# Layer 2 of a four-layer graph network: W_out applied on edge rows, and a node pass with folded weights and nothing on GpSimd

## The diff under test

- In the message pass each group of four rows of running sums is also transposed on TensorE, copied out by ScalarE, multiplied by `Wo`, and written by VectorE with `bo` added; this is what GpSimd scatters. `agg` is filled with `bo` in place of zeros, and the carry is taken with `bo` subtracted.
- The node pass adds `agg` and `x` directly. Its transpose of the sums, its copy and its product with `Wo` are gone.
- The gain of ln1 is multiplied into `W1` (`wg`), its bias goes through `W1` into `b1`. The residual `h` is accumulated in PSUM by a product of the same transposed rows with `wh`, a diagonal of the gain with the mean over the outputs taken off. `W2` and `b2` have the mean over the outputs taken off as well, so ln2 needs no mean: VectorE multiplies by the inverse deviation and `ln2_g` in one instruction per tile (`gained`).
- ln1's scaling moves from VectorE to ScalarE, ln2's from ScalarE to VectorE; `x + ln2_b` moves from GpSimd to VectorE. The other five GpSimd additions and products are gone.
- The node pass has other lags (the last stage 13 in place of 16, the store 16 in place of 19), and two PSUM banks for `ps_v` and `ps_h` in place of one.

The diff, cut to its core (of removed lines only some are shown; they stand in the kernel above):

```diff
             def _(pe):
-                nc.tensor.matmul(ps_c[:], self.carry_f[:], ro[:, XR - 1, G - 1, 0:D], start=True, stop=True).then_inc(summed, 1)
+                pe.wait_ge(bared, 1)
+                nc.tensor.matmul(ps_c[:], self.carry_f[:], bare[:], start=True, stop=True).then_inc(summed, 1)
...
+                nc.vector.tensor_tensor(bare[:], last, bias[:], ALU.subtract).then_inc(bared, 1)
...
-                            load_rows(sp, agg[:, nodes, :], zero[:], filled)
+                            load_rows(sp, agg[:, nodes, :], blank[:], filled)
...
+                    dve.wait_ge(weights, 16 * len(W))
                     if fill:
-                        V.memset(zero[:], 0.0).then_inc(fills, 1)
-                    dve.wait_ge(weights, 16 * len(W))
+                        V.tensor_copy(blank[:], over_tiles(bo[:], Z)).then_inc(fills, 1)
...
+    def message_pass(self, keep, S, F, H, dst):
         with ExitStack() as ctx:
             sb = lambda name, shape, dt=F32: self.sb(ctx, pre + name, shape, dt)
+            ro, o, msg = sb("ro", [P, XR, G, D]), sb("o", [P, XR, G, D]), sb("msg", [P, ER, G, D])
+            fT, wo, bo = sb("fT", [128, 2, G, P]), sb("wo", [D, D]), sb("bo", [P, D])
             inv, weight = sb("inv", [P, XR, G, H]), sb("weight", [P, XR, G, H])
             pcols = sb("pcols", [P, XR, G], I32)
+            inverted, weighted, made, summed, copied, go, blank, loaded, turned, ev, mm, out = (self.sem(pre + n) for n in (
+                "inverted", "weighted", "made", "summed", "copied", "go", "blank", "loaded", "turned", "ev", "mm", "out"))
             put = [self.sem(pre + f"put{k}") for k in range(XR)]
             with ExitStack() as c2:
+                ps_f, ps_o = ([self.ps(c2, pre + f"{n}{k}", [128, G, 128]) for k in range(2)] for n in ("ps_f", "ps_o"))
                 block = c2.enter_context(nc.Block())
+                @block.sync
+                def _(sp):
+                    sp.dma_start(wo[:], self.a["L2_gnn_Wo"]).then_inc(loaded, 16)
+                    sp.dma_start(bo[:], rows_of(self.a["L2_gnn_bo"], P)).then_inc(loaded, 16)
+                @block.tensor
+                def _(pe):
+                    def turn(st):
+                        st.ready(pe, summed, G)
+                        st.freed(pe, ev, 2)
+                        for k in range(G):
+                            i = nc.tensor.transpose(ps_f[st.slot(2)][:, k, 0:P], ro[:, st.slot(XR), k, :], self.ident[0:P, 0:P])
+                        i.then_inc(turned, 1)
+                    def product(st):
+                        st.ready(pe, ev)
+                        st.freed(pe, out, 2)
+                        for k in range(G):
+                            i = nc.tensor.matmul(ps_o[st.slot(2)][0:P, k, :], fT[:, st.slot(2), k, :], wo[:], start=True, stop=True)
+                        i.then_inc(mm, 1)
+                    pe.wait_ge(loaded, 32)
+                    pipeline(pe, ESTEPS, EU, [(1, product), (0, turn)])
+                @block.scalar
+                def _(act):
+                    def evac(st):
+                        st.ready(act, turned)
+                        st.freed(act, mm, 2)
+                        nc.scalar.copy(fT[:, st.slot(2)], ps_f[st.slot(2)][:, :, 0:P]).then_inc(ev, 1)
+                    pipeline(act, ESTEPS, EU, [(0, evac)])
 
                 @block.vector
                 def _(dve):
                     V = nc.vector
-                    V.memset(ro[:, XR - 1, G - 1, 0:D], 0.0).then_inc(blank, 1)
+                    V.memset(ro[:, XR - 1, G - 1, :], 0.0).then_inc(blank, 1)
                     dve.wait_ge(blank, 1)
+                    dve.wait_ge(loaded, 32)
+                    def put_out(st):
+                        st.ready(dve, mm)
+                        st.sent(dve, put, 16 * G)
+                        V.tensor_tensor(o[:, st.slot(XR)], ps_o[st.slot(2)][0:P], over_tiles(bo[:]), ALU.add).then_inc(out, 1)
 
                     def invert(st):
                         st.freed(dve, made, XR)
@@ -1119,18 +1152,25 @@
                                         weight[:, st.slot(XR)].unsqueeze(3).to_broadcast([P, G, H, D // H]), ALU.mult).then_inc(made, 1)
 
                     def add(st):
+                        slot = st.slot(XR)
                         st.ready(dve, made)
-                        self.running_sum(dve, st, ro, msg, st.slot(ER), put, summed)
+                        st.freed(dve, turned, XR)
+                        for k in range(G):
+                            before = ro[:, slot, k - 1, :] if k else ro[:, (slot - 1) % XR, G - 1, :]
+                            if k or st.has(1):
+                                dve.wait_ge(summed, st.j * G + k)
+                            V.scalar_tensor_tensor(out=ro[:, slot, k, :], in0=before, scalar=self.in_row[:, bass.ds(st.j * G + k, 1)],
+                                                   in1=msg[:, st.slot(ER), k, :], op0=ALU.mult, op1=ALU.add).then_inc(summed, 1)
 
                     columns = lambda st: self.columns(dve, st, [(pcols, self.put_i)], put, 16 * G, copied)
-                    pipeline(dve, ESTEPS, EU, [(2, columns), (4, add), (3, make), (1, weigh), (0, invert)])
+                    pipeline(dve, ESTEPS, EU, [(6, put_out), (6, columns), (4, add), (3, make), (1, weigh), (0, invert)])
 
                 @block.gpsimd
                 def _(pool):
-                    pipeline(pool, ESTEPS, EU, [(0, lambda st: self.scatter(pool, st, pcols, ro, dst, put, copied, go, [(summed, G)]))])
+                    pipeline(pool, ESTEPS, EU, [(0, lambda st: self.scatter(pool, st, pcols, o, dst, put, copied, go, [(out, 1)]))])
                     for k in range(XR):
                         pool.wait_ge(put[k], 16 * G * (ESTEPS // XR))
-            self.carry_fix(l, ro, dst, width)
+            self.carry_fix(2, o[:, XR - 1, G - 1, :], bo, dst)
 
@@ -1795,98 +1835,89 @@
 
     def nodes_transformer(self):
...
+            w1, w2 = (self.sb(ctx, pre + n, shape) for n, shape in (("w1", [D, F * D]), ("w2", [D, F, D])))
+            wg, wh = self.sb(ctx, pre + "wg", [D, F * D]), self.sb(ctx, pre + "wh", [D, D])
+            rows, b1 = self.sb(ctx, pre + "rows", [P, 4, D]), self.sb(ctx, pre + "b1", [D, F])
+            cols, red, red_p = self.sb(ctx, pre + "cols", [D, 2]), self.sb(ctx, pre + "red", [D, F]), self.sb(ctx, pre + "red_p", [P, 1])
+            hT, hid = sb("hT", 2, 128, P), self.sb(ctx, pre + "hid", [128, 2, F, G, P])
+            n1, z = sb("n1", 2), sb("z", 2)
+            t, v, wv = (sb(n, MR) for n in ("t", "v", "wv"))
...
-            ps_t, ps_h, ps_o, ps_v = (self.ps(ctx, pre + n, [128, G, 128]) for n in ("ps_t", "ps_h", "ps_o", "ps_v"))
+            ps_h, ps_v = ([self.ps(ctx, pre + f"{n}{k}", [128, G, 128]) for k in range(2)] for n in ("ps_h", "ps_v"))
...
+            loaded, own, shifted, ready, tsum, trh, evh, f1, relu, f2, vsum, side3, wsum, go = (self.sem(pre + n) for n in (
+                "loaded", "own", "shifted", "ready", "tsum", "trh", "evh", "f1", "relu", "f2", "vsum", "side3", "wsum", "go"))
+            ln1, ln2, ln3 = LayerNorm(self, ctx, pre + "ln1"), LayerNorm(self, ctx, pre + "ln2", on_vector=True), LayerNorm(self, ctx, pre + "ln3")
+            vecs = ("ln1_b", "b2", "ln2_g", "ln2_b")
+            consts = [(w1[:], a["L2_gnn_W1"]), (w2[:], a["L2_gnn_W2"].rearrange("(f i) o -> i f o", f=F))]
...
+            columns = [(b1[:], a["L2_gnn_b1"].rearrange("(f i) -> i f", f=F)),
+                       (cols[:, 0:1], a["L2_gnn_ln1_g"].rearrange("(d a) -> d a", a=1)), (cols[:, 1:2], a["L2_gnn_ln1_b"].rearrange("(d a) -> d a", a=1))]
+            n_const = 16 * (len(consts) + len(columns))
+            row = lambda n: rows[:, vecs.index(n), :]
...
             @block.sync
             def _(sp):
-                pipeline(sp, NSTEPS, R, [(0, lambda st: load(sp, st, [(tr, 1), (side, 1), (side3, 1)])),
...
+                pipeline(sp, NSTEPS, R, [(0, lambda st: load(sp, st, [(tsum, 1), (side3, 1)])), (16, lambda st: store(sp, st, o, ln3))])
...
             @block.tensor
             def _(pe):
...
+                mm, kw = nc.tensor.matmul, dict(skip_group_check=True)
+                def turn(st):
+                    st.ready(pe, ln1.scaled)
+                    st.freed(pe, evh, 2)
...
+                        i = nc.tensor.transpose(ps_h[st.slot(2)][:, k, 0:P], n1[:, st.slot(2), k, :], self.ident[0:P, 0:P])
+                    i.then_inc(trh, 1)
+                def up(st):
+                    st.ready(pe, evh)
+                    st.freed(pe, vsum, 2)
...
+                        mm(ps_v[st.slot(2)][0:P, k, :], hT[:, st.slot(2), k, :], wh[:], start=(k == 0), stop=False, **kw)
...
+                        mm(ps_f[f][:], wg[:, f * D:f * D + D], hT[:, st.slot(2)], start=True, stop=True).then_inc(f1, 1)
...
                 def down(st):
...
+                            i = mm(ps_v[st.slot(2)][0:P, k, :], hid[:, st.slot(2), f, k, :], w2[:, f, :],
```

(122 more changed lines are left out.)

51 lines of the change are left out of this document (1 added, 50 removed).

## What the kernel has to compute

```python
agg = jax.ops.segment_sum(messages, tgt, num_segments=n).reshape(n, HID)
out = agg @ Wo + bo
h = _layer_norm(x + out, ln1_g, ln1_b)
ff = jax.nn.relu(h @ W1 + b1) @ W2 + b2          # 128 -> 512 -> 128
return _layer_norm(h + ff, ln2_g, ln2_b)
# and outside:
x = _layernorm(x + _L2_gnn_ref(x, ...), axis=-1)
```

## The kernel as it stood

| what | value |
|---|---|
| median of 3 runs | 4905.65 us (4899.45 to 4926.9) |
| profiled execution: own time, span | 4911.12 us, 4909.0 us |
| busy over the span | TensorE 3607.8, VectorE 3334.7, GpSimd 3238.3, ScalarE 2625.7 us |
| message pass, stretch 2500 to 2600 us: busy | GpSimd 79.90, VectorE 40.26, TensorE 0.00 us; granted clock 0.50 |
| node pass, stretch 3500 to 3700 us: busy | TensorE 197.20, VectorE 189.15, GpSimd 178.64, ScalarE 165.59 us; granted clock 1.00 |

### Its profile

One profiled execution on the slowest core, in us unless ns is written; L12 is line 12 of the kernel. 1 busy time (PEld: TensorE's weight loads), 2 busy tenths in 40 slices (PEclk: granted clock), 3 DMA queues, 4 the chain that ended last, 5 costly groups with the idle time before them and its releaser, 6 DMA issues. The chain is left out here.

```text
span 4909.0 us, 88557 instructions
## 1 busy us (share of the span) xinstructions
PE 3607.8 (73%) x18570; PEld 2632.3 (54%) x18570; DVE 3334.7 (68%) x13964; ACT 2625.7 (53%) x7429; POOL 3238.3 (66%) x2636
## 2 busy tenths in 40 slices
PE   5777747866999766388600099999995888975997
PEld 4666646645777644266400077777773556652443
DVE  5777777765777676265644289888994555668875
ACT  4776655764888743122200058878885666651222
POOL 6888824774444277666367589888884777752655
PEclk9998879987999977699855599999997988887998
DMA  5666634545666565222111223323322555541332
GB/s 136 187 183 179 178 92 127 148 115 141 198 189 191 165 177 157 63 72 69 36 26 31 69 68 89 85 79 88 88 63 68 142 149 147 156 114 51 95 84 67
DMA packets 400319, 559.73 MB, mean 114 GB/s; under 512 B 167571, under 2 KB 184169, under 8 KB 399880
## 3 DMA queue, kind: packets, MB, share of 16 engines
q1 hardware_dynamic: 236716, 439.21, 30.5%
q0 software_dynamic: 161040, 115.30, 10.4%
q10 hardware_dynamic: 2124, 0.98, 0.1%
HBM read 285.65 MB, written 283.18 MB: 116 GB/s over the span
## 5 line engine op out<-in xcount | busy, mean ns | idle before, releaser
L712 POOL DMA_INDIRECT e_xs<-x_after,e_ixs x600 | 732.8, 1221 | 501.5 <-DVE e_ixs L492 303.7
L502 POOL DMA_INDIRECT x_after<-m_u_o,m_pcols x400 | 477.6, 1194 | 336.0 <-issue 329.5
L502 POOL DMA_INDIRECT out_x<-m_u_o,m_pcols x200 | 238.9, 1194 | 276.8 <-issue 180.7
L1869 PE MATMUL n_ps_v<-n_w,n_hid 128*125 128x128 f32 x3200 | 380.8, 278 | 15.1 <-DVE n_v L1968 11.2
L1869 PEld LDWEIGHTS n_ps_v<-n_w,n_hid 128*125 128x125 f32 x3200 | 361.8, 190 | 32.3 <-DVE n_v L1968 12.6
L1895 ACT ACTIVATE n_hid<-n_ps_f,n_b 128x500 f32<-128x500 f32 x400 | 271.0, 678 | 181.6 <-PE n_ps_f L1862 178.8
L1862 PE MATMUL n_ps_f<-n_hT,n_w 128*128 128x500 f32 x800 | 353.5, 585 | 0.0
L2115 ACT ACTIVATE e_lone_o<-e_lone_o,e_lone_lnnb,e_lone_lnrs 125x128 f32<-125x128 f32 x800 | 326.5, 480 | 0.0
L502 POOL DMA_INDIRECT agg<-m_ro,m_pcols x200 | 240.9, 1205 | 125.6 <-DVE m_pcols L492 65.6
L805 ACT COPY e_xsT<-e_ps_s 128x500 f32<-128x500 f32 x200 | 112.7, 563 | 392.4 <-PE e_ps_s L741 364.3
L712 POOL DMA_INDIRECT e_xs<-in_x,e_ixs x200 | 250.3, 1252 | 65.8 <-issue 58.6
(11 more groups left out here) (412 smaller groups left out, 11633.6 us busy)
## 6 DMA issues: line engine op xcount, KB each, us to landing
e_lone_x<-x_after SPq DMA_DIRECT2D x200, 224.0 KB
xd_rows<-e_xd SPq DMA_DIRECT2D x150, 224.0 KB
m_x<-xd_rows SPq DMA_DIRECT2D x150, 224.0 KB
e_lone_x<-in_x SPq DMA_DIRECT2D x100, 224.0 KB
agg<-e_zero SPq DMA_DIRECT2D x50, 448.0 KB
x_after<-e_lone_x SPq DMA_DIRECT2D x100, 224.0 KB
sums<-m_ro SPq DMA_DIRECT2D x100, 224.0 KB
y_rows<-m_u_o SPq DMA_DIRECT2D x100, 224.0 KB
```

Source lines behind the costliest of these rows:

```text
L502: self.nc.gpsimd.indirect_dma_start(dst, bass.IndirectOffsetOnAxis(cols[:, slot, k:k + 1], 0), ro[:, slot, k, :], None, bounds_check=N_NOD ...
L712: nc.gpsimd.indirect_dma_start(rows[:, slot, k, :], None, x_in, bass.IndirectOffsetOnAxis(ix[:, slot, k:k + 1], 0)).then_inc(got[slot], 16)
L1869: i = nc.tensor.matmul(ps_v[0:P, k, :], hid[:, st.slot(2), f, k, :], w2[:, f, :], start=(f == 0), stop=(f == F - 1), skip_group_check=True)
```

## A guess before measuring

TensorE was taken to bound the node pass, GpSimd's issues the message pass. 4906 - 11 - 10 - 4 + 7 = 4888 us; up to 43 us more, weighed at a quarter, gave 4878 us, range 4845 to 4900.

## On the chip

The edit hardly moved the run time (-0.31%).

Over 20 runs each, the changed kernel took 4888.85 us (median, 4879.98 to 4917.46) and the kernel before 4904.61 us (4897.21 to 4926.9): a ratio of 0.9969, 95% interval 0.9957 to 0.9981, or by that ratio 15 us less (9 to 21). The profiled execution of the changed kernel took 4880.93 us, its span 4879.2 us.

A forecast was written before the change was run, and what follows sets the result against it.

The forecast's parts named there:

- One group of transposes gone, worth nothing: Node pass: removing one group, 0.43 us on TensorE, only leaves it idle before the down product; step stays about 8.75 us.
- a quarter's weight to the wait being partly hidden: Node pass: if the relu wait is partly hidden, up to 43 us more come off; weighed at a quarter.
- The chance of 0.52 for more than 0.5% faster: Whole kernel: faster by over 0.5% 0.52, within 0.5% 0.40, slower 0.08.
- Hiccups gone, 11 us, thanks to the second PSUM bank: Node pass steps: a second ps_v bank removes TensorE's waits for VectorE to empty the single one, 0.11 x 99, 11 us gained.
- GpSimd's additions weren't the bound: Node pass: GpSimd's additions take nearly as long as the step but do not set its pace; TensorE does.
- VectorE needs about 7.5 us per step once GpSimd's additions are gone: Node pass: VectorE, no longer slowed by GpSimd's additions, should need about 7.5 us per step.
- Start of the pass 10 us shorter: Node pass fill, 33.4 us before: two iterations fewer and no GpSimd, less about 4 us of folding, gain 10 us.
- its end 4 us shorter: Node pass end: the shorter drain gains 4 us.
- Message pass 6 us longer: Message pass: stays bound by GpSimd's issues; loading Wo and a later first scatter cost about 6 us once.
- Its rival for a slower kernel: Message pass: the longer chain holds back scatters by 1 us a step, 50 us, giving 4930 us; chance of slower 0.08.
- The fill of `agg` with `bo`, put at 1 us: Filling `agg` with `bo` in place of zeros costs 1 us.

## Looking back

### Why the prediction was right in its direction and sum, and where its steps missed

**The main cause.** The change takes work from every engine in the node pass, and the pass hardly gets shorter, because one wait sets its step (four tiles of rows, from one down product, the hidden layer times `W2`, to the next): TensorE can't start the down product before ScalarE has put the last relu through, and that relu ends 0.93 us after the last up product (rows times `W1`) has been issued. Before, two groups of transposes (0.43 us each) filled this gap; the change removed one, and TensorE now idles there in each of the 100 steps. The undisturbed step is 8.75 us before and 8.76 after. Two runs show that the wait sets it: with the product by `wh`, the same instructions, moved from in front of the up products to behind them, so that it fills the gap, the step fell to 8.15 us and the changed kernel from about 4889 to 4831.11 us; with the transposes run twice, so that TensorE had the removed work back, the pass took 870.3 us against 870.4. The little that was gained came from elsewhere: 12.0 us at the start of the pass and 10.6 in its steps, which before were now and then disturbed, less 10.7 lost in the message pass.

The trace of before shows it too, in its last steps, where the transposes of the sums had already ended and the down product was the first to wait:

```profile
3644.31 3.76 PE L1869 MATMUL n_ps_v<-n_w,n_hid 128*125 128x128 f32 x32
...
3652.14 0.59 PE L1834 MATMUL n_ps_t<-ident,n_s 125*128 125x125 f32 x4
3652.57 0.59 PE L1834 MATMUL n_ps_h<-ident,n_h 125*128 125x125 f32 x4
3653.07 3.76 PE L1869 MATMUL n_ps_v<-n_w,n_hid 128*125 128x128 f32 x32
...
3660.89 0.59 PE L1834 MATMUL n_ps_h<-ident,n_h 125*128 125x125 f32 x4
3661.82 3.76 PE L1869 MATMUL n_ps_v<-n_w,n_hid 128*125 128x128 f32 x32 [0.34 <-ACT n_hid L1895]
...
3670.58 3.76 PE L1869 MATMUL n_ps_v<-n_w,n_hid 128*125 128x128 f32 x32 [0.34 <-ACT n_hid L1895]
...
3678.46 3.76 PE L1869 MATMUL n_ps_v<-n_w,n_hid 128*125 128x128 f32 x32 [0.34 <-ACT n_hid L1895]
```

(TensorE's timeline: start us, duration us, what, idle before; `n_ps_t` is the transpose of the sums, `n_ps_h` that of the first norm's rows.) From 3644.31 to 3653.07, with two groups of transposes and no wait, the step is 8.76 us; from 3653.07 to 3661.82, with one group and a wait, it is 8.75. Only where the Wo product is over as well, from 3670.58 to 3678.46, does it fall, to 7.88 us.

The prediction's terms, each against the traces before and after:

- **One group of transposes gone, worth nothing (right, but not held to).** The step was said to stay about 8.75 us; it is 8.76. But the prediction then gave a quarter's weight to the wait being partly hidden, which moved its time from the sum of 4888 us to 4878. Nothing was hidden: the matmuls wait 0.34 us before each down product. The sum without that weight meets the 4888.85 us measured, in part by luck: it took off 18 us, the stretches that were rewritten gave 12.5, and the medians differ by 15.8. The chance of 0.52 for more than 0.5% faster leaned on the same weight, and the measured gain is 0.31%.
- **Hiccups gone, 11 us, thanks to the second PSUM bank (size met by luck, reason not borne out).** Six times in the node pass of before, about every ten steps, TensorE waited for VectorE to empty `ps_v`, the one bank of the down product's sum. This is the step that failed: the prediction gave the gain to the second bank alone. With the one bank kept and only GpSimd's six operations per step cut to one column in 128, the pass fell from 881.0 to 864.7 us, so one bank makes no hiccups where VectorE isn't slowed. Whether a second bank alone would have removed them was not run; the changed kernel has both. They were worth 16 us and not 11: the six waits are 11.2 us, and after three of them the down product took 5.42 in place of 3.76 us at a lower granted clock, 5.0 us more.

  Two things delayed VectorE there. Each time it first sat idle for 3.6 to 4.1 us without a wait that the profile names; the changed kernel still has six such idle stretches, of 2.9 us each, but TensorE doesn't wait there. And GpSimd's work drew its instructions out: the add in front of the last norm took up to 1769 ns beside it and at most 683 without. How the delay divides between the two is open: at the last of the six waits that add took 0.68 us, and TensorE still waited 1.10 us. The Trainium skill, page "SBUF — State Buffer", section "SBUF: two separate sides", says that a VectorE instruction with two SBUF inputs and a GpSimd instruction that reads SBUF exclude each other for their whole length. That add has two such inputs, and these times agree.

  The change gets only 10.6 of the 16 us, because in the kernel before the last steps were shorter: its Wo product ran ahead and ended first (the 7.88 us steps above, seven of them, 6 us in all), while the product by `wh` goes on to the last step. The prediction's 11 us came from a mean of 8.86 us per step, in which the short last steps hid a third of the hiccups. It met the size because the change took these short steps away as well, which it did not say.
- **GpSimd's additions weren't the bound (right for the step, wrong beyond).** At one column in 128 the step stayed 8.75 us. Yet the kernel before became some 25 us faster by it (0.9949, 0.9926 to 0.9972): 16 us in the hiccups and 8 in the start of the pass, from the last constant's arrival to the first down product (33.4 to 25.4 us).
- **VectorE needs about 7.5 us per step once GpSimd's additions are gone (right).** In the changed kernel, from 2950 to 3700 us it idled 126 us over 86 steps, 1.5 us each, so it works 7.3 of the 8.76; with the product by `wh` moved behind the up products it still kept up at 8.15 us per step.
- **Start of the pass 10 us shorter (12.0), its end 4 us shorter (0.4).** The start was about right (33.4 to 21.4 us; the kernel before with GpSimd's work cut reached 25.4). The end was mis-sized: last stages three iterations earlier saved no more than 0.4 us from the last down product to layer 3 (22.4 to 22.0 us).
- **Message pass 6 us longer (mis-sized: 10.7).** The message pass took 317.6 us before and 328.3 after; in the two runs that changed only the node pass again it took 328.3 and 328.4. At its start VectorE now waits 3.1 us for the load of `bo`; from there to the first scatter it is 9.5 us in place of 4.8, with a chain of transposes, copy and product in it; and from the first scatter to the last 303.4 in place of 300.4. The last 3 us were not in the prediction. Its rival for a slower kernel, scatters held back by 1 us per step, did not come: 3.0 us over 50 steps is 0.06.

In all, the rewritten stretches (message pass, arrival of the last constant, start of the node pass, its steps, its end) give 10.7 - 0.2 - 12.0 - 10.6 - 0.4 = -12.5 us. The fill of `agg` with `bo`, put at 1 us, can't be told from what the unchanged code varies by (its stretch ended between 2455.4 and 2469.9 us in three executions).

### What to carry to other kernels

Work taken off the busiest engine is worth only what it does not uncover: look at what runs between a producer's last instruction and the wait of its consumer, and keep independent work there; in the changed kernel the same four products per step were worth about 58 us by standing behind the up products and not in front of them. Busy shares don't show this: the changed kernel with its transposes doubled had TensorE busy 200.00 of 200 us at the same step of 8.75 us. The Trainium skill, page "Perfetto Trace Analysis", section "Identifying the Most-Contended Engine", says that the busy share of matmuls is not a good measure of how near a kernel is to the chip's limit. That pair of runs agrees: 192.21 us busy without the second transposes and 200.00 with them, at the same step.

### What the runs showed of the hardware that wasn't expected

- In the changed message pass TensorE is busy 52.65 of 100 us from 2500 us on and 51.32 from 2600 on, and the granted clock stays at 0.50, the 1.2 GHz level, as it did with TensorE idle: its group of eight products takes 2.07 us there and 1.04 in the node pass, at 1.00. The work moved into the message pass runs at half speed. From the first to the last scatter the pass is only 3.0 us longer (303.4 in place of 300.4), while GpSimd is as busy as before (79.90 of 100 us).
- In the node pass of before, the six waits of TensorE for VectorE were 2.02, 1.92, 1.89, 2.35, 1.92 and 1.10 us long. After the first, second and fourth the granted clock fell (0.69 on average over the 5.5 us that followed) and the down product took 5.42 us; after the others it stayed at 1.00 and the product took 3.76. So two waits of the same length, 1.92 us, had different prices.
- VectorE's instructions were stretched by GpSimd's only in part: the add that empties the down product's sum, with one input in PSUM, took 674 to 692 ns before and 678 to 692 ns without GpSimd's work, while ln1's scaling, with one SBUF tensor input, took up to 1487 ns beside it and at most 350 without.
